# Moving a down product between the up products, and centring y between row maxima

### What is the reference?

```python
def bit_linear(x, w, b, dim_in):
    x_norm = simple_rms_norm(x, dim_in)
    x_q = activation_quant(x_norm)      # per row: round(x * 127 / max|x|)
    w_q = weight_quant(w)               # sign(w) * mean|w|
    return jnp.einsum('bsd,od->bso', x_q, w_q) + b
...
h = bit_linear(x, w1, b1, DIM)
h = jax.nn.gelu(h, approximate=False)
return bit_linear(h, w2, b2, INNER)
...
x = x + jnp.tanh(g_xattn[0]) * _L0_xattn_ref(_layernorm(x, axis=-1), ctx_2048, ctx_2048)
x = x + jnp.tanh(g_ffn[0]) * _L0_ffn_ref(_layernorm(x, axis=-1), ...)
```

### What does the change do?

The second down product of the older batch (tile 1 of f - 1) writes to the bank `ps_q[1]` instead of `ps_f[0]`. Its halves stand after `up(f, 2)` and after `up(f, 4)`, instead of ahead of the scores 12 and 13; `turn_y` now stands ahead of those scores. ACT's `keep_down` of it, and the square of the first half of tile 1 of h, stand between gelus. DVE does the statistics, centring and rounding of y between its row maxima 10 to 15, and `k_largest` ahead of the maxima 14 and 15. POOL does `gain_of_y` and `split_dq` ahead of the scalar work for h, and `finish` of the moved product behind it. SP stores tile 1 of the older batch between the two moves of h.

```diff
+        def down_bank(f, t):
+            if f >= alone:
+                return ps_s[f - alone][:, t, :]
+            return ps_q[1][:].rearrange("p a b -> p (a b)") if t else ps_f[0][:, :]
...  SP
                 if 1 <= f <= alone:
-                    for t in range(NT):
-                        store(f - 1, t)
+                    store(f - 1, 0)
                 if f >= 0:
-                    for t in range(NT):
-                        move_h(f, t)
+                    move_h(f, 0)
+                if 1 <= f <= alone:
+                    store(f - 1, 1)
+                if f >= 0:
+                    move_h(f, 1)
...  POOL
-                if 1 <= f <= alone:
-                    finish(f - 1, 1)
-                if ffn:
-                    add_b2(f)
                 if 0 <= y < B:
                     gain_of_y(y)
+                if ffn:
+                    add_b2(f)
+                if 1 <= y < B:
+                    split_dq(y)
                 if ffn:
                     rms_gain(f, 0)
                     rms_limit(f, 0)
                     round_h(f, 0)
                     rms_back(f, 0)
-                if 1 <= y < B:
-                    split_dq(y)
+                if 1 <= f <= alone:
+                    finish(f - 1, 1)
...  ACT
-                    if 1 <= f <= alone:
-                        keep_down(f - 1, 1)
                     for t in range(NT):
                         turn_y(f, t)
...
                     gelu(f, 4)
+                    if 1 <= f <= alone:
+                        keep_down(f - 1, 1)
                     gelu(f, 5)
-                    if not attn:
-                        square(f, 1, 0)
+                    square(f, 1, 0)
                     gelu(f, 6)
                     gelu(f, 7)
...
                     exp(n, 2)
-                    if ffn:
-                        square(f, 1, 0)
                     keep_oT(n, 0)
...  PE
+                if p == 1 and n >= 3:                     # times_v
+                    pe.wait_ge(down_kept, NT * (n - 2) + CREDIT)
...
-                        pe.wait_ge(down_kept, NT * f + CREDIT)       # up(f, 0)
+                        pe.wait_ge(down_kept, NT * f - 1 + CREDIT)
...
-                        pe.wait_ge(down_kept, NT * f + 1 + CREDIT)   # down(f, 1, 0)
+                        pe.wait_ge(bias_ready, f + 2)
...
                     scores(n, 11)
-                if 1 <= f <= alone:
-                    down(f - 1, 1, 0)
-                    down(f - 1, 1, 1)
+                if ffn:
+                    for t in range(NT):
+                        turn_y(f, t)
                 if attn:
                     scores(n, 12)
                     scores(n, 13)
                 if ffn:
-                    for t in range(NT):
-                        turn_y(f, t)
                     for k in range(3):
                         up(f, k)
+                if 1 <= f <= alone:
+                    down(f - 1, 1, 0)
                 if attn:
                     scores(n, 14)
                     scores(n, 15)
...
                     up(f, 4)
+                    if 1 <= f <= alone:
+                        down(f - 1, 1, 1)
                     up(f, 5)
...  DVE
-                    row_max(n, 10, 11, 12, 13, 14, 15)
+                    row_max(n, 10, 11)
+                if 0 <= y < B:
+                    y_stats(y, y_group(y, 3))
+                    y_centre(y)
+                if attn:
+                    row_max(n, 12, 13)
+                if 0 <= y < B:
+                    y_limit(y)
+                    y_round(y)
+                    if y:
+                        scale_y(y)
+                if prep2:
+                    k_largest(after)
+                if attn:
+                    row_max(n, 14, 15)
                     split_max(n)
                 if prep:
                     scale_exp(n + 1)
-                if 0 <= y < B:
-                    sums = y_group(y, 3)
+                if ffn:
+                    largest_h(f, 0, 0)
                 if attn:
                     spread_max(n)
...
-                if prep2:
-                    k_largest(after)
-                if ffn:
-                    largest_h(f, 0, 0)
-                if 0 <= y < B:
-                    y_stats(y, sums)
-                    y_centre(y)
                 if ffn:
                     largest_h(f, 0, 1)
                 if prep2:
                     k_largest_all(after)
-                if 0 <= y < B:
-                    y_limit(y)
-                    y_round(y)
-                    if y:
-                        scale_y(y)
+                if ffn:
+                    largest_h(f, 1, 0)
+                if n and prep:
+                    row_max(n + 1, 0, 1)
                 if ffn:
                     round_h(f, 0)
                     if f == last_attn:
                         finish(alone, 0)
-                    largest_h(f, 1, 0)
...
+                if ffn:
+                    largest_h(f, 1, 1)
                 if prep2:
                     stats1(after)
-                if ffn:
-                    largest_h(f, 1, 1)
                 if n and prep:
-                    row_max(n + 1, 0, 1)
+                    row_max(n + 1, 2, 3)
                 if prep2:
                     norm1(after)
                     k_scales(after)
-                if n and prep:
-                    row_max(n + 1, 2, 3)
...
+                scale_att(n, 2)
                 y_group(n, 1)
+                scale_att(n, 3)
+                late_residual(n, 3)
                 if prep2:
                     k_low(after)
-                scale_att(n, 2)
-                scale_att(n, 3)
-                late_residual(n, 3)
```

More of the change, by code:

```diff
@@ L541, in _ @@
                     copy_v(n)
-                if 1 <= f <= alone:
-                    finish(f - 1, 1)
+                if 0 <= y < B:
+                    gain_of_y(y)
                 if ffn:
                     add_b2(f)
-                if 0 <= y < B:
-                    gain_of_y(y)
+                if 1 <= y < B:
+                    split_dq(y)
                 if ffn:
@@ L691, in keep_down @@
                 act.wait_ge(out_stored[t], 16 * (f + CREDIT))
-                act.activation(y_out[t][:], ps_f[0][:, :], ACT.Copy,
+                act.activation(y_out[t][:], down_bank(f, t), ACT.Copy,
                                scale=dq_h[f % 2][:, t:t + 1]).then_inc(down_kept, 1)
@@ L862, in turn_y @@
                     pe.wait_ge(bias_ready, f)
+                    pe.wait_ge(down_kept, NT * alone + CREDIT)
                 else:
@@ L897, in up @@
                           start=False, stop=True).then_inc(up_ready, 1)
-            def down_bank(f, t):
-                return ps_f[0][:, :] if f < alone else ps_s[f - alone][:, t, :]
             def down(f, t, half):
```

### Where does the old version spend its time?

The page is one execution under the profiler, slowest core; times in us unless marked ns, Lnnn a source line. Parts: engine busy times, 40 slices in busy tenths (PEclk is TensorE's granted clock), DMA queues, the critical chain, the costliest instruction groups (busy, mean ns, idle before and its releaser), DMA issues.

```text
span 462.2 us, 6194 instructions
## 1 busy us (share of the span) xinstructions
PE 319.2 (69%) x1994; PEld 173.1 (37%) x1994; DVE 288.1 (62%) x713; ACT 244.0 (53%) x358; POOL 213.5 (46%) x387
## 2 busy tenths in 40 slices
PE   0053765576856887498938878498839882988695
PEld 0021443353423543255414543264425541543242
DVE  5749468969385665939495756939482838064442
ACT  1925483296463717374743826374835373549550
POOL 6500341242336632756346541765364636556851
PEclk9998597699795989688996989698968997799899
DMA  5999825601642069202942078205720402030424
GB/s 209 376 211 335 167 94 150 124 1 47 144 83 47 2 148 216 47 1 47 216 107 42 17 174 175 48 0 103 171 46 1 70 23 46 1 70 23 93 45 136
DMA packets 112623, 46.85 MB, mean 101 GB/s; under 512 B 103760, under 2 KB 103760, under 8 KB 112080
## 3 DMA queue, kind: packets, MB, share of 16 engines
q1 hardware_dynamic: 109904, 38.07, 38.2%
q10 hardware_dynamic: 2688, 8.39, 4.7%
HBM read 17.05 MB, written 4.19 MB: 46 GB/s over the span
## 4 chain that ended last, share of the span: by engine, by line
PE 46%; DVE 22%; POOL 10%; issue 9%; ACT 5%; DMA 4%; SPq 3%; POOLq 0%; ACTq 0%; DVEq 0%
PE ps_f L917 9%; PE ps_f L894 9%; PE ps_q L840 9%; DVE neg_max L1118 5%; PE ps_s L826 3%; SPq L326 2%; PE ps_f L896 2%; PE ps_f L854 2%; DVE q_src L1071 2%; PE ps_s L806 2%; PE ps_s L803 2%; DMA hT<-h_int 2%; DVE q_stack L1139 2%; POOL pT L523 2%; DMA b_row<-in_b 2%
## 5 line engine op out<-in xcount | busy, mean ns | idle before, releaser
L1118 DVE TENSOR_REDUCE neg_max<-ps_s 128x3 f32<-128x384 f32 x128 | 65.8, 553 | 78.7 <-PE ps_s L806 78.6
L676 ACT ACTIVATE pT<-ps_s,exp_scale 128x768 f32<-128x768 f32 x64 | 57.7, 902 | 97.1 <-PE ps_s L827 96.1
L840 PE MATMUL ps_q<-pT,v_aug 128*64 128x256 f32 (+1 forms) x512 | 69.2, 401 | 29.7 <-POOL pT L523 29.4
L523 POOL TENSOR_SCALAR_AFFINE_SELECT pT<-pT 128x256 f32<-128x256 f32 x128 | 54.7, 453 | 68.9 <-ACT pT L676 67.8
L894 PE MATMUL ps_f<-w_sign,yT 128*128 128x512 f16 x256 | 68.9, 393 | 10.3 <-ACT yT L650 6.2
L662 ACT ACTIVATE h<-ps_f,dq_y 128x512 f32<-128x512 f32 x64 | 42.9, 683 | 29.1 <-PE ps_f L896 28.6
L840 PEld LDWEIGHTS ps_q<-pT,v_aug 128*64 128x64 f32 x512 | 36.6, 161 | 57.9 <-POOL pT L523 34.3
L801 PE MATMUL ps_s<-k_stack,q_stack 96*128 96x128 f16 x128 | 31.1, 243 | 32.0 <-DMA k_stack<-k_src 20.3
L826 PE MATMUL ps_s<-q_stack,k_stack 128*128 128x256 f16 x128 | 34.1, 319 | 22.6 <-ACT pT L676 22.6
L917 PE MATMUL ps_f<-w_sign,hT 128*128 128x512 f16 x192 | 46.9, 394 | 1.0 <-DMA hT<-h_int 1.0
L1227 DVE TENSOR_REDUCE amax_h<-h 128x1 f32<-128x1024 f32 x32 | 38.6, 1212 | 9.6 <-ACT h L662 9.6
(11 more groups left out here) (136 smaller groups left out, 620.7 us busy)
## 6 DMA issues: line engine op xcount, KB each, us to landing
x_in<-in_x SPq DMA_DIRECT2D x8, 512.0 KB, 3.4
v_in<-in_ctx SPq DMA_DIRECT2D x8, 512.0 KB, 4.6
out_y<-y_out SPq DMA_DIRECT2D x16, 256.0 KB, 2.3
h<-in_w1T ACTq DMA_DIRECT2D x2, 1024.0 KB, 11.7
h<-in_w2T ACTq DMA_DIRECT2D x2, 1024.0 KB, 6.4
h_int<-in_w1T ACTq DMA_DIRECT2D x1, 1024.0 KB, 13.9
hT<-in_w1T ACTq DMA_DIRECT2D x1, 1024.0 KB, 15.9
h_int<-in_w2T ACTq DMA_DIRECT2D x1, 1024.0 KB, 5.3
```

Of the source, the lines that this page charges most:

```text
L523: last = pool.affine_select(out=diag, in_=diag, pattern=[[0, 2], [1, P]], compare_op=ALU.is_ge, fill=0.0, base=0, channel_multiplier=-1)
L676: act.activation(pT[p % 4][:], ps_s[0][:, :, 0:CAUSAL], ACT.Exp, scale=exp_scale[n % 2][:]).then_inc(exp_done, 1)
L840: last = pe.matmul(ps_q[p % 2][2 * HD * j:2 * HD * (j + 1), 0, queries], v_aug[:, k, 2 * p + j, :], pT[p % 4][:, j, keys], start=k == 0, s ...
L1118: dve.tensor_reduce(neg_max[:, :, ORDER[i]], score_bank(i)[:, 0:CAUSAL].rearrange("p (s k) -> p s k", k=P), AX.X, ALU.max, negate=True).th ...
```

### How long did it take before?

| what | value |
|---|---|
| time, median of 3 runs | 462.75 us (461.03 to 463.26) |
| the profiled execution | 463.92 us, span 462.2 us |
| PE busy | 319.2 us (69%) |
| DVE busy | 288.1 us (62%) |
| ACT busy | 244.0 us (53%) |
| POOL busy | 213.5 us (46%) |
| chain that ended last | PE 46%, DVE 22%, POOL 10%, issue 9%, ACT 5%, DMA 4% |

### What did the forecast say?

No engine full; a chain from PE's up products through DVE and small GpSimd operations back to PE bounds a step. Terms 1.0 + 1.0 + 1.5 + about 1 give 4.5 us; some 2.2 stay in six steps, 13 us: 450 us, range 441 to 460.

### What happened to the run time?

New time over old: 0.934, so faster.

The kernel after takes 431.52 us (median of 4 runs, 430.42 to 433.8) beside 462.36 us before: a ratio of 0.934, with a 95% interval of 0.930 to 0.939.

The account below looks back on a forecast made before the run.

Parts of the forecast that it names:

- The main cause: Ahead of the first product with v: GpSimd's small operations delay its mask, about 4.7 us of PE waiting in each step.
- The step that failed: From first product with v to whole step: of 4.5 us gained, some 2.2 us stay in each of six steps, 13 us.
- 4.5 us a step: Until the first product with v: 1.0 GpSimd run, 1.0 yT wait, 1.5 largest-k wait, about 1 DVE order.
- the later half of the step: Behind the first product with v: closer to PE's and ScalarE's own work; the square between gelus gives about 0.7 us back.
- only shifted: The moved down product, 3.62 us of PE time, was said to be only shifted.
- The 1.26 us addition of that product's output: GpSimd's run ahead of the mask: this addition replaces y's gain and the split, leaving about 1 us net gain.
- The way to the other side: DVE takes y's chain before row maxima 14 and 15; PE stalls over 1 us a step, about 468 us; slower 0.08.
- a step for about 44 us: Whole step: about 44 us, with no engine full, bound by a chain through PE, DVE and GpSimd.

### Why was the prediction right in its direction and wrong in its size?

The prediction was 450 us, within 441 to 460 us. The measured time was 431.5 us beside 462.4 us.

**The main cause was found.** The prediction said that in each step of the pipeline a run of small GpSimd operations for y and h holds up GpSimd's mask of the probabilities, and with it PE's first product with v, and that making y earlier takes part of them out. With only this order changed (VectorE's work for y between the row maxima, `k_largest` ahead of the last ones, GpSimd's gain and split of dq ahead of the work for h) the kernel took 423.8 us beside 462.5 us, and PE's wait for the mask fell from 29.4 to 8.5 us. Of the two pieces that were put back one at a time, the split of dq is the larger: with it behind the work for h again, that kernel took 445.5 us. With `k_largest` back in its old place it took 430.3 us. The other 10 us or so were not taken apart.

**The step that failed** is the one from the gain up to the first product with v to the gain of the whole step. The prediction summed 4.5 us a step up to that product, and then let the later half of the step, behind it, take 2.3 us back, since that half is closer to PE's own work. The later half took nothing back: over six steps it became 8.4 us shorter (137.3 to 128.9 us). The first half gave 3.2 us a step on average and not 4.5 (155.2 to 135.9 us over six steps). Two things were overlooked in the later half.
- The change also moves `k_low` behind the last scaling of the attention's output. Alone this brought the kernel from 462.5 to 452.9 us, and the later halves of five steps from 119.4 to 109.7 us, because PE had waited up to 2.0 us for that output near the end of a step. The prediction read the step only up to the first product with v, and so never priced this edit.
- A late mask can be paid for twice. With only y's order changed, the same five later halves fell from 119.4 to 114.5 us, although the wait for the attention's output stayed. With the split of dq alone put back they rose to 121.1 us: PE was busy for 107.4 us instead of 99.1 us with the same matmuls, at granted clocks of 0.82 to 0.87 instead of 0.91 to 1.00, since it stayed longer at 1.2 GHz behind the mask. So 1.4 us of GpSimd work, in seven steps and in six of them ahead of the mask, cost 21.8 us. The Trainium skill (TensorE: Matmul & The Clock Gate, section "What's actually happening") says that the gate follows how busy PE has been of late; the two traces agree with that. No run here held the clock and moved the mask, so how much of the 21.8 us is the clock's is read from rows and not isolated. A longer pause does not by itself mean a lower clock: with `k_low` moved alone the waits for the mask were 3.6 to 5.2 us, and the clocks behind them 0.87 to 0.92.

**The first half fell short because of one collision.** A tiny VectorE operation of y's chain, amax_y, stood still for 2.34 us while GpSimd added b2. With that addition put behind the split, the first half gave 4.3 us a step (155.2 to 129.5 us), close to the 4.5 of the sum, and the kernel took 422.9 us.

**The end was left out.** Behind the last product with v the change gained 4.8 us. Before, PE waited 3.7 us for the split of the last batch's dq, which stood behind the work for h. That wait is gone after, but the next one, for yT, grew from 0.99 to 2.74 us; PE was also busy for 1.7 us less there, at a granted clock of 1.00 instead of 0.97.

**The down product: said to be only shifted, and that held by itself.** Alone it brought 462.5 to 460.1 us. In company it cost: the whole change without it took 426.9 us, with it 431.5 us, and PE's wait for the mask was 7.4 us without and 14.2 us with it. The 1.26 us addition of that product's output, which the prediction had seen, stands in front of the mask in the kernel after.

**The way to the other side was real, and smaller.** The prediction feared that VectorE would reach row maxima 14 and 15 late, because it waits for y's gain ahead of them, and that PE would stall by over 1 us a step. PE's wait for the split maxima rose from 2.6 to 19.0 us in total. Of this, 8.7 us lie in the first two steps, where PE had waited 7.7 and 3.7 us for the largest k before. In the steady steps it was up to 2.59 us, and most of that came from amax_y and not from y's gain: with the addition of b2 behind the split, amax_y took 0.16 us and the wait was 1.00 us. So the change left 8.6 us of its gain in this place of the addition.

**A reading that was wrong without harm.** The prediction took a step for about 44 us. From one copy of v to the next the steps 2 to 6 last 45.5 to 51.8 us. No term of the sum hangs on this.

**What stays open.** The parts do not add up: y's order gives 38.7 us, the later `k_low` 9.6 us and the down product 2.4 us alone, but together only 30.8 us. Putting the addition of b2 behind the split gives 8.6 us back, and taking the down product's move out gives 4.6 us; the two were not done together, and in the second run amax_y was still long in five of eight steps. Neither the move of the square nor the rest of VectorE's later order was run by itself.

### What carries over to other kernels?

Where PE waits for one engine's in-order list, look for short operations in front of the releasing one whose inputs could be ready earlier, and move those first. Price them by the stretch behind the wait as well, since PE may come out of the pause at the low clock and stay there for longer. Read every edit of a diff up to the end of the step, and after a reordering look for operations whose duration has grown although their shape has not: they can tell of two engines that now run side by side and shouldn't. Look at the neighbours of such an operation too: when a long GpSimd addition moves by a few tenths of a microsecond, it catches another one.

### What did the runs show of the hardware that was not expected?

- A VectorE `tensor_tensor` on 128x2 elements took 2.34 us instead of 0.16 us when it began 0.03 us after a GpSimd `tensor_tensor` of 2.35 us. A VectorE operation of 0.16 us on as many elements (qs_y), which began 1.21 us into such an addition, took 1.16 us and ended with it. Row maxima read from PSUM kept their 0.5 us each beside the same addition.
- The pause just ahead of a product does not tell its clock. With y's order alone, and each time behind a pause of 2.66 us for the exponential, eight products with v took 1.54 us (1.2 GHz) after 1.60 us of waiting for the mask, 1.55 us after 0.78 us, and 0.87 us (2.4 GHz) after 0.86 us.
